# Later activation of the experts' hidden tiles on ScalarE and VectorE, and a turn moved into the middle of the shared expert's half

**Profiler page.** How to read it: one execution, slowest core, us unless ns; L and a number is a source line. 1 busy time by engine, 2 the same in 40 slices (tenths; PEclk the granted TensorE clock), 3 DMA queues, 4 the chain that set the end, 5 groups by cost and what they waited for, 6 DMA issues and landing times.

```text
span 1250.8 us, 19640 instructions
## 1 busy us (share of the span) xinstructions
PE 1178.7 (94%) x7362; PEld 930.8 (74%) x7362; DVE 932.6 (75%) x954; ACT 808.8 (65%) x1002; POOL 0.2 (0%) x4
## 2 busy tenths in 40 slices
PE   4997999977999999999999999999999999999998
PEld 3446577757877877887778788877877787788775
DVE  4213344456799879978996998799789969996995
ACT  1110343325878678868876886878588867877792
POOL 0000000000000000000000000000000000000000
PEclk9997999999999999999999999999999999999998
DMA  7506000072799989989998999899989989998990
GB/s 260 234 1 269 0 1 1 1 216 81 269 334 373 320 288 347 367 288 310 360 354 272 339 365 349 266 347 362 318 296 335 372 272 330 355 351 283 333 361 35
DMA packets 206991, 331.89 MB, mean 265 GB/s; under 512 B 15722, under 2 KB 165565, under 8 KB 206190
## 3 DMA queue, kind: packets, MB, share of 16 engines
q1 hardware_dynamic: 206958, 331.44, 77.3%
HBM read 330.36 MB, written 1.05 MB: 265 GB/s over the span
## 4 chain that ended last, share of the span: by engine, by line
PE 70%; ACT 10%; DVE 10%; issue 8%; DMA 1%; SPq 0%; DVEq 0%; ACTq 0%
PE ps L1211 12%; PE ps L1200 9%; PE ps L1241 7%; PE ps L1205 7%; PE ps L1224 7%; PE ps L1216 6%; ACT w_hi L517 6%; DVE w_lo L806 5%; PE ps L1128 4%; PE ps L1022 2%; PE ps L993 2%; ACT late L550 2%; PE ps L1100 1%; DVE x_sb L799 1%; PE ps L1068 1%
## 5 line engine op out<-in xcount | busy, mean ns | idle before, releaser
L806 DVE TENSOR_TENSOR w_lo<-raw,w_hi 128x2048 fp32r<-128x2048 f32 x288 | 655.4, 2287 | 115.4 <-ACT w_hi L517 115.1
L517 ACT ACTIVATE w_hi<-raw 128x2048 fp32r<-128x2048 f32 x288 | 541.1, 1907 | 80.1 <-PE ps L1241 25.6
L1200 PE MATMUL ps<-xs_hl,w_hi 128*128 128x160 f32 x2048 | 325.2, 255 | 0.0
L1200 PEld LDWEIGHTS ps<-xs_hl,w_hi 128*128 128x128 f32 x2048 | 316.2, 189 | 5.3
L1205 PE MATMUL ps<-w_lo,xs_hl 128*80 128x256 f32 x1024 | 293.7, 287 | 12.9 <-DVE w_lo L806 12.9
L1205 PEld LDWEIGHTS ps<-w_lo,xs_hl 128*80 128x80 f32 x1024 | 154.6, 151 | 28.9 <-DVE w_lo L806 24.6
L1211 PE MATMUL ps<-w_hi,hid_hi 128*80 128x512 f32 x512 | 162.3, 398 | 9.0 <-DVE hid_lo L822 9.0
L1211 PE MATMUL ps<-w_hi,hid_lo 128*80 128x512 f32 x512 | 160.0, 393 | 0.0
L1216 PE MATMUL ps<-w_lo,hid_hi 128*80 128x512 f32 x512 | 139.1, 393 | 0.0
L550 ACT ACTIVATE late<-late,b_e 128x80 f32<-128x80 f32 x256 | 71.8, 353 | 86.5 <-DVE late L819 86.5
L1216 PEld LDWEIGHTS ps<-w_lo,hid_hi 128*80 128x80 f32 x512 | 75.6, 148 | 42.9
(11 more groups left out here) (233 smaller groups left out, 1272.3 us busy)
## 6 DMA issues: line engine op xcount, KB each, us to landing
raw<-in_L_ffn_w_dram SPq DMA_DIRECT2D x256, 1024.0 KB, 6.6
raw<-in_L_ffn_sw_dram SPq DMA_DIRECT2D x32, 1024.0 KB, 7.7
ring<-in_L_attn_Wout_dram SPq DMA_DIRECT2D x4, 2048.0 KB, 15.2
ring<-in_ctx_dram SPq DMA_DIRECT2D x2, 2048.0 KB, 9.3
ring<-in_L_attn_Wkvb_dram SPq DMA_DIRECT2D x1, 4096.0 KB, 24.0
ring<-in_L_attn_Wqb_dram SPq DMA_DIRECT2D x1, 3072.0 KB, 17.6
late<-in_L_ffn_wu_dram SPq DMA_DIRECT2D x24, 128.0 KB
arena<-in_L_attn_Wkva_dram SPq DMA_DIRECT2D x1, 1280.0 KB, 16.4
```

The costliest lines, as they stand in the source:

```text
L517: nc.scalar.activation(w_s[0][:, n % SPLIT, :], raw[:, n % RAW, :], ACT.Copy).then_inc(w_hi_done, 1)
L806: nc.vector.tensor_tensor(w_s[1][:, n % SPLIT, :], raw[:, n % RAW, :], w_s[0][:, n % SPLIT, :].bitcast(F32), ALU.subtract).then_inc(w_lo_d ...
L1200: last = mm(two_parts[:, x, j].rearrange("p h s -> p (h s)"), hi[:, c, j * P:(j + 1) * P], xs_hl[:, c].rearrange("p h s -> p (h s)"), star ...
```

**Starting point.**

| what | value |
|---|---|
| time, median of 3 runs | 1253.68 us (1252.59 to 1258.39) |
| the profiled execution | 1252.57 us, its span 1250.8 us |
| PE busy | 1178.7 us (94%) |
| PE weight loads busy | 930.8 us (74%) |
| DVE busy | 932.6 us (75%) |
| ACT busy | 808.8 us (65%) |
| HBM read | 330.36 MB, 265 GB/s over the span |
| DVE low parts (L806) | x288, 2287 ns each |
| ACT high parts (L517) | x288, 1907 ns each |
| raw weights by DMA | 1024 KB each, 6.6 us from issue to landing (median) |

**Computes.**

```python
# cap = 40, E = 8 experts, K = 2 choices, D = 1024, F = 4096
h = gelu(jnp.einsum('ecd,edf->ecf', buf, w1) + b1[:, None, :])
y = jnp.einsum('ecf,efd->ecd', h, w2) + b2[:, None, :]
a = jnp.einsum('ecr,erd->ecd', gelu(jnp.einsum('ecd,edr->ecr', buf, wd)), wu)
y = y + a
tok = y[e, jnp.minimum(pos_c, cap - 1)]
out = out + tok * keep[:, None].astype(x.dtype) * w[:, None]
...
sh = gelu(xt @ sw1 + sb1) @ sw2 + sb2
sh = sh + gelu(xt @ swd) @ swu
out = out + 0.2 * sh
```

**Patch.** For steps k of 1 and up, ACT's Gelu and high part of the hidden tile, and DVE's low part, come one half later (after half 4k+6, the first w2 half that uses them, instead of 4k+5). For step 0 they come one half earlier, and so does DVE's addition. TensorE's turn of step 0 is issued between the two column blocks of the shared expert's second s1 half, instead of behind that half. The shared expert's Gelu and high part on ACT move one half back (5 to 6, 7 to 8). In w2, TensorE runs all products with the hidden tile's high part first and waits for the low part only ahead of the products with it; it did both for each j in turn. The wait on b1e_ready goes to step 0's Gelu, which is now the first reader of the biases.

```diff
--- before.py
+++ after.py
@@ -515,9 +515,8 @@
                 act.wait_ge(raw_in[n % RAW], 16 * (NHALF // RAW * e + n // RAW + 1))
                 act.wait_ge(w_used, at + 1)
                 nc.scalar.activation(w_s[0][:, n % SPLIT, :], raw[:, n % RAW, :], ACT.Copy).then_inc(w_hi_done, 1)
-                if n == 5:
+                if n == 6:
                     act.wait_ge(w_used, NHALF * e + 4 + SPLIT)
-                    act.wait_ge(b1e_ready, e + 1)
                     for j in range(4):
                         last = nc.scalar.activation(shid[:, j, :], ps[:, 6 + j // 2, (j % 2) * TOK:(j % 2 + 1) * TOK],
                                                     ACT.Gelu, bias=b1_e[:, NF + j:NF + j + 1])
@@ -534,7 +533,7 @@
                 if n == 34:
                     act.wait_ge(wub_in, 80 * e + 80)
                     nc.scalar.activation(wub_st[:, :, :], wub_raw, ACT.Copy).then_inc(wub_hi_done, 1)
-                if n == 7:
+                if n == 8:
                     act.wait_ge(sgelu_done, e + 1)
                     nc.scalar.activation(shid_s[0][:, :, :], shid, ACT.Copy).then_inc(shid_hi_done, 1)
                 for k in range(STEPS):
@@ -544,7 +543,9 @@
                         nc.scalar.activation(a_sb, ps[0:SLOTS, 2, :], ACT.Copy).then_inc(a_copied, 1)
                         act.wait_ge(hid_ready, STEPS * e + k + 1)
                         nc.scalar.activation(hid_q, two_parts[:, :, :, 0, :], ACT.Copy).then_inc(part_copied, 1)
-                    if n == first + 5:
+                    if n == first + (6 if k else 4):
+                        if k == 0:
+                            act.wait_ge(b1e_ready, e + 1)
                         act.wait_ge(turned_added, STEPS * e + k + 2)
                         for j in range(4):
                             last = nc.scalar.activation(hid[:, j, :], hid[:, j, :], ACT.Gelu,
@@ -813,11 +814,11 @@
                     if n == FIRST_HALF["w1", k] + 3:
                         dve.wait_ge(part_copied, STEPS * e + k + 1)
                         nc.vector.tensor_tensor(hid_q, hid_q, two_parts[:, :, :, 1, :], ALU.add).then_inc(parts_added, 1)
-                    if n == FIRST_HALF["w1", k] + 4:
+                    if n == FIRST_HALF["w1", k] + (4 if k else 3):
                         dve.wait_ge(a_turned, STEPS * e + k + 1)
                         dve.wait_ge(parts_added, STEPS * e + k + 2)
                         nc.vector.tensor_tensor(hid, hid, turned, ALU.add).then_inc(turned_added, 1)
-                    if n == FIRST_HALF["w1", k] + 5:
+                    if n == FIRST_HALF["w1", k] + (6 if k else 4):
                         dve.wait_ge(hid_hi_done, STEPS * e + k + 1)
                         nc.vector.tensor_tensor(hid_s[1][:, k % 2, :, :], hid, hid_s[0][:, k % 2, :, :].bitcast(F32),
                                                 ALU.subtract).then_inc(hid_ready, 1)
@@ -1174,6 +1175,14 @@
                               start=(c == 0), stop=(c == NC - 1))
                 last.then_inc(adapt_ps, 1)
 
+            def turn_lows(e, q):
+
+                pe.wait_ge(a_copied, STEPS * e + q + 1)
+                pe.wait_ge(turned_added, STEPS * e + q + 1)
+                for j in range(4):
+                    last = turn(turned[:, j, :], a_sb[:, j * P:(j + 1) * P], ident[0:SLOTS, 0:SLOTS])
+                last.then_inc(a_turned, 1)
+
             def half(e, n):
 
                 kind, k, x = HALVES[n]
@@ -1184,7 +1193,7 @@
                 if n == FIRST_HALF["s1", 0] + 3:
                     pe.wait_ge(ga_ready, e + 1)
                 if kind == "w2" and x == 0:
-                    pe.wait_ge(hid_ready, STEPS * e + k + 2)
+                    pe.wait_ge(hid_hi_done, STEPS * e + k + 1)
                 if kind == "s2" and x == 0:
                     pe.wait_ge(parts_added, STEPS * e + STEPS + 1)
                     pe.wait_ge(shid_ready, 2 * e + 2)
@@ -1205,8 +1214,10 @@
                             mm(ps[0:SLOTS, 2, x * TOK:(x + 1) * TOK], xs_hl[:, i // 2, 0, :], lo[:, i // 2, :],
                                start=(i == 0), stop=(i == 2 * NC - 2))
                 elif kind == "w2":
-                    for j in range(2):
-                        for part in range(2):
+                    for part in range(2):
+                        if part == 1 and x == 0:
+                            pe.wait_ge(hid_ready, STEPS * e + k + 2)
+                        for j in range(2):
                             for a in range(2):
                                 mm(ps[0:SLOTS, 4 + a, :], hid_s[part][:, k % 2, 2 * x + j, :], hi[:, j, a * HALF:(a + 1) * HALF],
                                    start=(k == 0 and x == 0 and j == 0 and part == 0), stop=False)
@@ -1217,6 +1228,8 @@
                                       start=False, stop=False)
                 elif kind == "s1":
                     for j in range(2):
+                        if x == 1 and j == 1:
+                            turn_lows(e, 0)
                         for w, act_part in ((hi, 0), (hi, 1), (lo, 0)):
                             if w is lo:
                                 pe.wait_ge(w_lo_done, NHALF * e + n + 1)
@@ -1242,13 +1255,9 @@
                                               w[:, j, (r % 2) * HALF:(r % 2 + 1) * HALF],
                                               start=first and not last_round, stop=(x == 1 and j == 1 and w is lo))
                 last.then_inc(w_used, 1)
-                for q in range(STEPS):
+                for q in range(1, STEPS):
                     if n == FIRST_HALF["w1", q] + 2:
-                        pe.wait_ge(a_copied, STEPS * e + q + 1)
-                        pe.wait_ge(turned_added, STEPS * e + q + 1)
-                        for j in range(4):
-                            last = turn(turned[:, j, :], a_sb[:, j * P:(j + 1) * P], ident[0:SLOTS, 0:SLOTS])
-                        last.then_inc(a_turned, 1)
+                        turn_lows(e, q)
                 if n == COMBINE:
                     pe.wait_ge(sgelu_done, e + 1)
                     combine(e, (0, 1))
```

**Forecast.** The prediction took TensorE as the bound in the expert rounds, with only its few waits to win: 9 us at step 0's hidden low part plus 8 us at low weights, 17 us, giving 1237 us, range 1231 to 1247.

**Effect.**

| what | before | after |
|---|---|---|
| time, median | 1253.99 us (1252.59 to 1258.39, 4 runs) | 1219.69 us (1217.67 to 1220.22, 4 runs) |
| span of the profiled execution | 1250.8 us | 1217.6 us |
| one expert round (adapter to adapter) | 116.4 us | 112.0 us |
| PE busy | 1178.7 us (94%) | 1167.9 us (96%) |
| raw weights, issue to landing | 6.6 us | 6.1 us |

Seven rounds that are 4.46 us shorter give 31.2 of the 33.2 us between the two spans; the last round and its end give 2.7, and the stretch ahead of the first round takes back 0.8.

The account below looks back on a forecast made before the run.

Parts of the forecast that it names:

- TensorE as the bound of the middle steps: Expert rounds, middle step: TensorE busy for all of 11.00 us, so the middle steps gain almost nothing.
- The waits on low weights: TensorE's waits early in the round, where DVE has extra work: a good half gone, 8 us.
- DVE catches up: Steps' copy goes ahead of Gelu and high part: DVE gets back most of 0.89 us idle in every step.
- The wait on step 0's hidden low part: TensorE's wait of 1.1 us once a round: gone as step 0's chain starts some 3 us earlier, 9 us.
- The sum: Whole kernel: 9 us from step 0's wait and 8 us from low-weight waits, 17 us gained.
- list of matmul waits: TensorE, seven rounds: 12.6 us for low weights, 7.8 us for hidden low parts; 23 us over eight rounds.
- DMA: no limit: Expert rounds: at share 1.06 and 375 GB/s, 2% more speed should pass, with some risk to the gain.
- The slower side: High part 0.5 us late for w2 in each of 56 steps: adds 28 us, gives 1265 us; chance of slower 0.04.

**Why the prediction was wrong: the middle steps were not paced by TensorE.**

Some terms first. In each step ACT copies every half of weights to a high part, DVE subtracts to get its low part, and TensorE multiplies with both. The w1 pair of a step is its two first-layer halves, measured on TensorE from their first matmul to the next stage's first. The middle steps are steps 5 to 7 of a round, and there are eight rounds.

**TensorE as the bound of the middle steps: wrong, and this is the step that failed.** The forecast read 11.00 us of busy TensorE in 11.00 us and concluded that there was almost nothing to win in these steps. In fact they were paced by a closed chain through ACT and DVE. In the kernel before, the starts run from DVE's addition at 722.00 over Gelu (722.52), high part (723.67), the next copy (724.05), two low parts (725.98), the drain's addition (730.40) and one more low part (730.79) to the next addition at 733.00, one step of 11.0 us later:

```profile
722.00 0.48 DVE L819 TENSOR_TENSOR late<-late,ps 128x320 f32<-128x320 f32 x1
730.40 0.48 DVE L815 TENSOR_TENSOR late<-late,ps 128x320 f32<-128x320 f32 x1
730.79 2.28 DVE L806 TENSOR_TENSOR w_lo<-raw,w_hi 128x2048 fp32r<-128x2048 f32 x1
733.00 0.48 DVE L819 TENSOR_TENSOR late<-late,ps 128x320 f32<-128x320 f32 x1
```

TensorE's own work is 10.63 us, as the changed kernel shows. The 0.33 us that a middle step's w1 pair lost were two waits on low weights, which the modelled, overlapping ends of the matmuls cover. They are seen in the distances between starts, here around the second wait:

```profile
724.33 0.28 PE L1205 MATMUL ps<-w_lo,xs_hl 128*80 128x256 f32 x1
724.45 0.35 PE L1200 MATMUL ps<-xs_hl,w_hi 128*128 128x160 f32 x2
724.74 0.35 PE L1205 MATMUL ps<-w_lo,xs_hl 128*80 128x256 f32 x1
724.93 0.35 PE L1200 MATMUL ps<-xs_hl,w_hi 128*128 128x160 f32 x2
725.11 0.28 PE L1205 MATMUL ps<-w_lo,xs_hl 128*80 128x256 f32 x1
```

These are matmuls of the kernel before, in groups of three that repeat with equal shapes. From 724.33 to 724.74 is 0.41 us, from 724.74 to 725.11 0.37 us, and further on the distance is 0.30 us, so about 0.18 us was lost there. The low part that the matmul at 724.74 needed had run on DVE from 722.40 to 724.68. The other 0.15 us was lost at the start of the step: the first matmul of low weights came at 722.14, 0.06 us behind the end of its low part and 0.15 us behind the step's first matmul, which the changed kernel's follows by 0.07 us. The matmuls show no idle entry for either. The weight loads show the first one:

```profile
722.14 0.15 PEld L1205 LDWEIGHTS ps<-w_lo,xs_hl 128*80 128x80 f32 x1 [0.19 <-DVE w_lo L806]
```

The proof that the chain and not TensorE set the pace is the kernel before with half of the Gelu of steps 1 and up left out: it took 16 us less (1237.5 against 1253.5), its middle steps fell to TensorE's 10.6 us, and ACT was still idle 0.84 us ahead of that Gelu. The change itself took 1.0 us a round out of the middle steps, 8 us in all, where the forecast had almost none.

That a busy matmul engine says little about the room that is left is also what the Trainium skill says, in "Perfetto Trace Analysis", section "Identifying the Most-Contended Engine": matmul busy share is not a good measure of how close TensorE is to roofline, since pipelined instructions look smaller in the trace, and the share of weight loads, or of peak arithmetic, is to be used. This trace agrees on the matmuls, which were busy for 100% of a middle step both when the chain held them up and when it did not. Weight loads were busy 8.75 us of 11.00 before and 8.67 of 10.63 after, 80% and 82%.

**The waits on low weights: right in kind, undersized.** The forecast took a good half of them as gone, 8 us. All that were shown for matmuls went, 12.9 us in the eight rounds, 1.6 us a round. Behind them lay the same hidden part as in the middle steps, so that the w1 pairs of steps 2 to 4 became 2.0 us a round shorter, 16 us in all. That DVE catches up because Gelu and high part no longer stand ahead of the copy that it waits for was forecast, and holds: with them moved back to their old place, all else changed, the kernel took 1235.9 us, 8.8 us of these waits were back, and the pair of step 4 was as late as before (6.28 us against 6.29).

**The wait on step 0's hidden low part: right.** The forecast put it at 9 us, gone because this low part would come some 3 us earlier. It came 5.5 us earlier in the round (11.5 us after its start instead of 17.0). The wait went, and the w1 pair ahead of it fell from 6.19 to 4.82 us, 1.37 us a round or 11 us. But it is worth something only because its chain starts earlier on ACT and DVE. A kernel in which TensorE alone avoided this wait, by taking the products with the high part first, took 1254.4 us against 1253.5: matmuls then waited 19.8 instead of 12.9 us for low weights.

**The sum.** 11 us at step 1, 16 us in steps 2 to 4 and 8 us in the middle steps are 35 us, against 34.3 measured. The forecast's 17 us were 9 and 8 us. So of what it lacked, 8 us lie in the middle steps, 8 in steps 2 to 4 and 2 at step 1. Its list of matmul waits could not have given them: all of that list is 21.9 us over the eight rounds (12.9 and 9.0; the forecast took the 12.6 and 7.8 us of its window for seven rounds and so came to 23). The list of weight loads was nearer, with 24.6 us of waits for low weights, of which 3.6 were left.

**DMA: no limit, as forecast.** It ran at a share of 1.06 in a middle step before and after, moved 375 and then 378 GB/s, and a transfer landed 6.1 us after its issue instead of 6.6. No wait in the expert rounds is put down to a DMA. The Trainium skill says in the same section of "Perfetto Trace Analysis" that the occupancy of the DMA engines is misleading and that HBM utilization is to be used. The trace agrees: at a share of 1.06, taken alone a sign of a limit, the step still became 3% shorter.

**The slower side: did not come, but it stood close.** It was a hidden high part that is late for w2. In one middle step of the changed kernel the high part ended at 821.56, over 1 us ahead of the start of w2 at 822.75. The low part was not in time: it ended at 822.78. The new order, high part first, hid that; with the old order and all else changed the kernel took 1230.8 us instead of 1219.7, 11 us more, a third of the gain. The order by itself won nothing. The forecast named neither effect.

The main cause in one sentence: the Gelu stood in a closed ACT and DVE chain of 11.0 us a step, longer than TensorE's 10.63 us, and taking it out, together with an earlier start of step 0, let TensorE run at its own pace in all steps of a round but steps 3 and 4 (pairs of 4.90 and 5.30 us instead of 4.81). Alone, the later Gelu (with the new order) gave 23 us; step 0's part (with the new order and the shared expert's later Gelu) gave 18 us. They overlap by 7.

**What to carry to other kernels.**

When an engine is shown busy throughout, compare the distances between the starts of its identical instructions in good and in suspect places, and read the waits of its weight loads too, before calling it the bound. Look for a closed chain between the feeding engines that comes round in exactly the step's time, and ask which of its pieces can be done one place later. An idle engine ahead of an instruction does not prove that the instruction is cheap: shortening it may still pay, and a kernel with half of it left out shows that. When a producer is moved later, let its consumer begin with the part that is ready first.

**What the runs showed that was not expected.**

Half of the Gelu left out was worth 16 us in the kernel before and 5 us in the changed one: what counted was less the amount of ACT's work than its place.

With TensorE's old order in w2 and all else changed, the w1 pairs of two middle steps took 4.97 us instead of 4.81, and no list of waits for matmuls shows the delay. The trace shows a chain that is 0.16 us longer than TensorE's work. The pair starts at 824.49; ACT's copy, which waited for TensorE, follows at 824.69, DVE's low part of it at 826.64, the hidden low part behind that at 828.85, and w2, which needs it under the old order, at 829.47, 4.98 us after the pair's start. The Gelu and the hidden high part run beside this on ACT and are done at 828.12. So it is DVE's low part ahead of the hidden one, and not Gelu, that holds w2 up.

Leaving step 0 as before made the pairs of steps 3 and 4 faster (4.78 and 5.01 us) than they are in the changed kernel (4.90 and 5.30 us): a part of what step 0's earlier chain gains in steps 1 and 2 is lost again in steps 3 and 4.
